# Turned edge attributes on the vector engine in layer one, and column numbers in a freed PSUM bank in all layers

## The diff under test

In layer one, the transposed attributes of the first four quads go to bank 5, and those of later quads to the last 128 columns of bank 6, which a sum (257 columns) leaves free. VectorE instead of ScalarE copies them to `at`. The transpose of quad Q+4 moves from behind the sums of quad Q to between its third and fourth sum; its copy stands between the third and the fourth flush of that quad. Bank 4 holds the column numbers from before layer one on, and all three layers compare against it.

```diff
+        column_numbers = bank[4][:, 0:P]
+        turned_attr = bank[6][:, 3 * P:4 * P]
@@ ScalarE
-                def copy_attr(Q, h, n):
-                    act.wait_ge(S("rec_turned"), Q + 1)
-                    if due(Q - TURN + 1):
-                        act.wait_ge(S("projected"), Q - TURN + 1)
-                    if due(n * 16):
-                        act.wait_ge(S(f"at_moved{h}"), n * 16)
-                    a.activation(at[:, h, :], bank[4][:, h % 4 * P:(h % 4 + 1) * P], ACT.Copy).then_inc(S("attr_ready"), 1)
...
                 if l == 0:
                     for q in range(5):
                         pack_attr(q, q, 0)
-                        if q < 4:
-                            copy_attr(q, q, 0)
                 for Q in range(QB + 6):
                     if Q < QB:
                         relu(Q, Q % TURN)
-                    if l == 0 and Q + 4 < QB:
-                        copy_attr(Q + 4, (Q + 4) % TURN, (Q + 4) // TURN)
                     if l == 0 and Q + 5 < QB:
                         pack_attr(Q + 5, (Q + 5) % TURN, (Q + 5) // TURN)
@@ TensorE
-                def turn(Q):
-                    if Q >= 4:
-                        pe.wait_ge(S("attr_ready"), Q - 3)
+                def turn(Q, place):
                     pe.wait_ge(S("attr_packed"), Q + 1)
-                    m.transpose(bank[4][:, Q % 4 * P:(Q % 4 + 1) * P], attc[:, Q % 2, :], ident).then_inc(S("rec_turned"), 1)
+                    m.transpose(place, attc[:, Q % 2, :], ident).then_inc(S("rec_turned"), 1)
...
                             pe.wait_ge(S("flushed_b"), l * TB + max(0, tile - 1))
+                        if l == 0 and k == 3 and Q + 4 < QB:
+                            turn(Q + 4, turned_attr)
                         m.matmul(bank[5 + tile % 2][:, :AC], oneh[:, Q % 2, k, :], msg[:, Q % 2, k, :], start=True, stop=True)\
                             .then_inc(S("summed"), 1)
                 if l == 0:
                     for q in range(4):
-                        turn(q)
+                        turn(q, bank[5][:, q * P:(q + 1) * P])
...
                         sums(Q)
-                    if l == 0 and Q + 4 < QB:
-                        turn(Q + 4)
@@ VectorE
+            st.did(v.tensor_copy(column_numbers, iota))
...
-                if l == 1:
-                    dve.wait_ge(S("attr_ready"), QB)
-                    st.run(v.tensor_copy(bank[4][:, :P], iota))
...
-                column_numbers = bank[4][:, :P] if l else iota
+                def copy_attr(Q):
+                    h = Q % TURN
+                    dve.wait_ge(S("rec_turned"), Q + 1)
+                    if Q >= TURN:
+                        dve.wait_ge(S("projected"), Q - TURN + 1)
+                        dve.wait_ge(S(f"at_moved{h}"), Q // TURN * 16)
+                    v.tensor_copy(at[:, h, :], turned_attr).then_inc(S("attr_ready"), 1)
...
+                if l == 0:
+                    for q in range(4):
+                        dve.wait_ge(S("rec_turned"), 4)
+                        v.tensor_copy(at[:, q, :], bank[5][:, q * P:(q + 1) * P]).then_inc(S("attr_ready"), 1)
...
                         flush_B(Q - 1, 2, wins)
+                        if l == 0 and Q + 3 < QB:
+                            copy_attr(Q + 3)
                         flush_B(Q - 1, 3, wins)
```

## What the kernel has to compute

```python
def _gcn_forward(x, edge_index, edge_type, edge_attr, weights, roots, biases, edge_w, edge_b):
    src, dst = edge_index                     # 100000 edges, 3125 nodes
    ew = edge_attr @ edge_w + edge_b          # 32 attributes -> 256
    rel_masks = [(edge_type == i) for i in range(3)]
    inv_cnt = [1 / max(segment_sum(m, dst), 1) for m in rel_masks]
    for l in range(3):
        residual = x
        msg = relu(x[src] * ew)
        out = 0
        for i in range(3):
            h = segment_sum(msg * rel_masks[i][:, None], dst) * inv_cnt[i][:, None]
            out = out + h @ weights[l, i]
        out = out + x @ roots[l] + biases[l]
        x = residual + relu(out)
    return x
```

## Baseline

| | |
|---|---|
| time, median of 3 runs | 5961.54 us (5959.02 to 5963.64) |
| profiled execution | 5950.92 us, span 5949.1 us |
| busy, whole span: PE, DVE, ACT, POOL | 4487.4, 4196.2, 2286.6, 4087.5 us |
| stretch of layer one (2350 to 3472 us): busy PE, DVE, ACT, POOL | 799.39, 772.42, 392.97, 824.05 us |
| stretch of layer two (3480 to 4580 us): the same | 795.71, 759.32, 342.50, 810.09 us |
| granted PE clock in these two stretches | 0.95, 0.94 |

### Profiler output for the unedited kernel

The page is one execution under the profiler, slowest core; times in us unless marked ns, Lnnn a source line. Parts: engine busy times, 40 slices in busy tenths (PEclk is TensorE's granted clock), DMA queues, the critical chain, the costliest instruction groups (busy, mean ns, idle before and its releaser), DMA issues.

```text
span 5949.1 us, 89553 instructions
## 1 busy us (share of the span) xinstructions
PE 4487.4 (75%) x25082; PEld 2797.4 (47%) x25082; DVE 4196.2 (71%) x9654; ACT 2286.6 (38%) x5880; POOL 4087.5 (69%) x4202
## 2 busy tenths in 40 slices
PE   6459987899888876777777767777776777777787
PEld 2135544666666644444444434444444444444455
DVE  8789986777777654666766757777675777777734
ACT  0038875555555523333333323333332223232321
POOL 1467777777777777777777757777776777777700
PEclk9579998888898888999999989999999999999979
DMA  5011111434333313444444434444444444445400
GB/s 149 19 40 29 29 26 37 108 107 107 106 102 101 93 35 111 135 135 129 133 133 131 134 104 139 139 138 139 139 139 117 137 139 138 140 138 140 137 25 22
DMA packets 445005, 624.93 MB, mean 105 GB/s; under 512 B 97099, under 2 KB 330261, under 8 KB 444564
## 3 DMA queue, kind: packets, MB, share of 16 engines
q0 software_dynamic: 187648, 457.52, 27.7%
q1 hardware_dynamic: 250164, 159.14, 9.5%
q10 hardware_dynamic: 6754, 2.96, 0.2%
HBM read 556.32 MB, written 62.94 MB: 104 GB/s over the span
## 4 chain that ended last, share of the span: by engine, by line
PE 25%; DVE 14%; issue 11%; POOL 10%; ACT 2%; DVEq 2%; DMA 1%; POOLq 0%; ACTq 0%; SPq 0%
PE banks L1173 13%; DVE acc_mem L1692 6%; POOL sort_mem L623 6%; DVE z_mem L1835 5%; PE banks L1203 4%; POOL recB_d L581 3%; PE banks L1161 2%; PE banks L1106 1%; PE banks L1116 1%; DMA sort_mem<-x_d,x_mem 1%; DVEq L1681 1%; DVEq L1692 1%; ACT z_mem L809 1%; PE banks L1158 1%; PE banks L1193 1%
## 5 line engine op out<-in xcount | busy, mean ns | idle before, releaser
L623 POOL DMA_INDIRECT sort_mem<-x_d,x_mem x2568 | 2454.3, 956 | 877.7 <-issue 764.3
L1173 PE MATMUL banks<-z_mem 128*128 128x257 f32 x5136 | 1567.7, 430 | 903.9 <-DVE acc_mem L1692 766.8
L1173 PEld LDWEIGHTS banks<-z_mem 128*128 128x128 f32 x5136 | 850.5, 199 | 1601.3 <-ACT z_mem L809 718.4
L1692 DVE TENSOR_TENSOR acc_mem<-acc_mem,banks 128x257 f32 x2568 | 1081.8, 421 | 556.0 <-PE banks L1173 383.0
L809 ACT ACTIVATE z_mem<-z_mem 128x512 f32<-128x512 f32 x1284 | 768.8, 628 | 1375.6 <-DVE z_mem L1835 1375.6
L1835 DVE TENSOR_TENSOR z_mem<-banks,sort_mem 128x512 f32<-128x512 f32 x1284 | 825.4, 685 | 412.3 <-PE banks L1161 301.6
L581 POOL DMA_INDIRECT recB_d<-acc_mem,sort_mem x680 | 708.6, 1042 | 410.6 <-DVE sort_mem L1423 205.4
L590 POOL DMA_INDIRECT acc_mem<-h_d,xnt_mem x808 | 798.3, 988 | 246.1 <-issue 235.5
L1049 PE MATMUL banks<-acc_mem,xnt_mem 128*128 128x257 f32 x1616 | 579.3, 483 | 44.0 <-DVE acc_mem L1635 41.8
L1635 DVE SCALAR_TENSOR_TENSOR acc_mem<-acc_mem,z_mem,banks 128x257 f32 x808 | 386.7, 479 | 114.8 <-PE banks L1049 100.4
L1161 PE MATMUL banks<-z_mem,x_mem 32*128 32x256 f32 x5136 | 422.1, 404 | 0.0
(11 more groups left out here) (355 smaller groups left out, 5714.1 us busy)
## 6 DMA issues: line engine op xcount, KB each, us to landing
x_mem<-recB_d SPq DMA_DIRECT2D x642, 68.0 KB
sort_mem<-x_d,x_mem POOLq DMA_INDIRECT x2568
x_mem<-at_d SPq DMA_DIRECT2D x428, 64.0 KB
at_d<-x_mem SPq DMA_DIRECT2D x214, 64.0 KB
acc_mem<-h_d,xnt_mem POOLq DMA_INDIRECT x808, 2.8
x_mem<-x_d SPq DMA_DIRECT2D x100, 128.0 KB, 2.5
acc_mem<-in_edge_attr SPq DMA_DIRECT2D x40, 312.5 KB
recB_d<-acc_mem SPq DMA_DIRECT2D x3, 3672.0 KB, 26.1
```

The source lines that it names most:

```text
L623: pool.indirect_dma_start(out=xg[h % XG][:, k, :], out_offset=None, in_=x_ds[l % 2], in_offset=bass.IndirectOffsetOnAxis(ap=reci[h][:, k, ...
L1173: m.matmul(bank[5 + tile % 2][:, :AC], oneh[:, Q % 2, k, :], msg[:, Q % 2, k, :], start=True, stop=True)\
L1692: v.tensor_tensor(a_, a_, bank_[:, :AC], ALU.add).then_inc(flushed, 1)
```

## On the chip

The edit saved 1.1% of the run time.

The changed kernel took 5892.47 us (median of 4 runs, 5890.24 to 5908.08) against 5962.59 us before: 70 us less by the medians. The ratio is 0.9887 with a 95% interval of 0.9871 to 0.9903, which is 67 us less (58 to 77).

A forecast was written before the change was run, and what follows sets the result against it. The prediction took GpSimd's gathers to set the pace, with a ceiling of 48 us; 24 us from shorter gathers plus 12 from waits made 36 us gained, with VectorE's additions mostly hidden: 5926 us, range 5909 to 5950.

The forecast's parts named there:

- the two mechanisms: Layer one: comparison from SBUF lengthens gathers, 974 against 946 ns (24 us); ScalarE's copy chains consecutive quads' sums (waits, 24 us).
- the additions: VectorE in layer one: copy about 0.28 us and transpose delay some 0.27 us a quad, mostly hidden under 5.0 us.
- only half of the waits: Waits of GpSimd and its chain in layer one: half of 24 us counted as gained by relieving ScalarE, 12 us.
- the 48 us: Ceiling of the gain: layer one's 856 gathers at layer two's pace, 0.057 us less each.
- the comparison's price: Gathers in layer one beside the comparison reading both operands from SBUF: 856 x 28 ns = 24 us gained.

## Looking back

### Why the prediction was wrong

**The main cause of the gain.** In layer one of the old kernel two limits met. GpSimd's gathers were lengthened by a comparison on VectorE that reads both operands from SBUF, and ScalarE, which runs in order, had to copy the transposed attributes before it could do the next ReLU, while the transpose stood behind the last sum of the quad before. So the sums of one quad held back the ReLU, and thereby the sums, of the next. The timeline of the old kernel shows one round of this chain, from transpose through copy, ReLU, first and third sum to the next transpose, in 4.77 us; the two rounds before it took 5.47 and 5.02.

```profile
2825.19 0.27 PE L1145 MATMUL banks<-ident,z_mem 128*128 128x128 f32 x1
2825.50 0.28 ACT L795 ACTIVATE x_mem<-banks 128x128 f32<-128x128 f32 x1 [2.77 <-PE banks L1145]
2826.35 1.15 ACT L809 ACTIVATE z_mem<-z_mem 128x512 f32<-128x512 f32 x2
2827.08 1.11 PE L1173 MATMUL banks<-z_mem 128*128 128x257 f32 x4 [0.96 <-ACT z_mem L809]
2828.96 1.16 PE L1173 MATMUL banks<-z_mem 128*128 128x257 f32 x4 [0.77 <-DVE acc_mem L1692]
2829.96 0.27 PE L1145 MATMUL banks<-ident,z_mem 128*128 128x128 f32 x1
```

The change takes away both limits at once. Layer one fell from 1155.2 to 1099.1 us, 1100.5 in a second trace, and the whole kernel from 5962.6 to 5892.5 us. Of the 56 us of layer one, 23 are shorter gathers (856 at 947 instead of 974 ns), 23 are waits between gathers that are gone (0.305 instead of 0.332 us each), and 10 are a shorter gap at the layer's end.

**Right: the two mechanisms, and that the additions hide.** With nothing changed but that ScalarE copies one quad later (and TensorE waits for that copy), layer one was 27.3 us and the kernel 35 us faster, and GpSimd's idle time per gather fell from 0.33 to 0.305 us: the chain through ScalarE was real. With the move made but the comparison left on SBUF, layer one was 39.6 us longer than with the full change, and the gathers took 996 ns instead of 947: the comparison's cost was real. The prediction added 0.55 us a quad to VectorE's 4.10 for its new copy and the shifted transpose, 4.65 in all. They cost 0.08: VectorE's wait for the sums grew by 0.07 us, and the copy fell into a gap between two flushes that was there before. Measured as the 4.10 us were, a quad took 4.18, well below the 5.0 us of its four gathers.

**Wrong: the step that only half of the waits would be gained.** The forecast was 36 us less, 24 from shorter gathers and 12 from waits; the kernel took 70 us less. The prediction had split the difference between layer one's and layer two's pace, 48 us, into 24 for shorter gathers and 24 for waits, and credited half of the latter, with nothing in the profile for that half. All of it came: after the change GpSimd's idle time per gather is that of layer two, 0.305 us. Up to the last gather layer one took 46 us less instead of the 36 forecast. The prediction's own rows spoke for it: once ScalarE is free, VectorE's quad lies well under the gathers' 5.0 us, and nothing it named was left to hold the other half back.

**Wrong: the 48 us were taken as the ceiling.** They priced only the 856 gathers. A layer also has an end, where GpSimd waits from the last gather until the last windows are stored. That gap was 38.07 us in layer one before and is 28.23 now (24.6 and 25.7 in the one after layer two). It goes with ScalarE's place in the chain, because the sums then no longer lag behind the gathers: with ScalarE's copy one quad later it was 28.49 us, with the comparison alone moved 41.16. These 10 us were in the trace and not in the sum. With them the traces account for 56 us.

**Wrong in part: the comparison's price was taken as fixed.** 856 x 28 ns = 24 us was its price on the old order of work, and between the two kernels the gathers did shrink by 23 us. But the price depends on the order of the other work. With the copies moved and the comparison still on SBUF the gathers are lengthened by 49 ns on average, not 28, and layer one gained only 16.5 us; the comparison's move on top of that gave 39.6. The traces show why. Of 856 gathers, 115 lasted over 1.0 us there, 1.31 us on average; in the kernel before it was 79, 1.25 us on average. Which gathers are hit goes by the moment at which they begin beside the comparison (the table in the last section), and every change of the order shifts these moments. On the other side, with the comparison from PSUM on the old order the gathers were 25 ns shorter and the kernel 0.54% slower; that run also delayed the transpose by 0.11 us, so it prices nothing. And a fill that costs GpSimd 19 us in all lengthened layer one by 8 us in the old kernel and by 17 to 18 in the new.

**Open.** The ratios of whole runs say 67 us less (58 to 77), and 59 (46 to 73) when repeated, by medians 70 and 63; the traces place 56 and 55 of them in layer one and nothing behind it. What is left of the difference lies ahead of layer one, which the eight traces reach between 2336.4 and 2350.0 us, or in the choice of executions: the profiled run of the old kernel was 12 us below its median, and the kernel before varied from 5941 to 5990 us in one series. So some of the distance to the forecast may be chance. No run was made with the comparison moved and the banks' order otherwise as before, since engines that share a bank need waits between them, and none with ScalarE's later copy and the comparison from PSUM together. So it isn't tested whether the 24 us of the comparison would have come through as long as the chain stood.

The Trainium skill bears on two of these points. Its page "SBUF — State Buffer", section "Who interferes with whom", says that a `tensor_tensor` with both inputs in SBUF contends with GpSimd's reads, and that the order of issue decides who blocks. The runs agree: gathers took 996 and 974 ns on average in the kernels with the comparison from SBUF and 947 in the one with an operand in PSUM, and the lengthened ones are those that began after the comparison (the table in the last section). The same section infers that such an operation doesn't slow the writing of descriptors; these gathers, which take their indices from SBUF, were slowed by up to 0.51 us beside it, so the measurement decides for this kind of DMA. Whether it is the reading of the indices that is held up isn't shown. The page "PSUM — Partial Sum Buffer", section "PSUM bank collisions raise a hardware error", says that two engines that access the same 32 partitions of one bank at the same time raise an error, even at disjoint columns. No run here shows such a collision. In the code the copy from bank 6 stands behind the third flush, which waits for all four sums of the quad, so TensorE is done with that bank.

### What to carry to other kernels

When two limits lie close to each other, as 5.1 us of gathers a quad and a chain of 4.8 to 5.5 us here, price them together: what one is worth depends on what else is in the way, as a fill that cost 8 us before the change and 17 to 18 after it shows. Look for an engine that runs in order and has an early consumer's work queued behind a late producer's result; here, copying one quad later gave 27 of the 56 us by itself. And when a stage speeds up, count its end too, where the lagging engines catch up.

### What the runs showed of the hardware

A fill of 128x128 float32 between two gathers occupied GpSimd for 0.22 us in the profile and cost 0.09 us, because the gap ahead of the next gather shrank from 0.30 to 0.17 us.

A gather lengthened by VectorE's comparison took up to 1.46 us where it takes 0.95, but only for some overlaps. The table counts all gathers of layer one that overlapped a comparison with both operands in SBUF, in three traces: the kernel before, the move with the comparison left on SBUF, and ScalarE's copy one quad later.

| the gather began | gathers | it took |
|---|---|---|
| before the comparison | 353 | 0.94 to 0.96 us |
| 0 to 0.04 us after it began | 50 | 0.94 to 0.95 us, but for one of 1.46 |
| 0.04 to 0.5 us after | 279 | 1.01 to 1.46 us, each of them lengthened |
| 0.5 to 0.6 us after | 30 | 0.94 to 0.99 us |
| later | 15 | 0.94 to 0.95 us |

The 279 all ended 1.50 to 1.51 us after the comparison began, whenever they themselves had begun, which is 0.82 us after the comparison's end (it takes 0.68). So it looks as if they stood still until the comparison was over. Of the 543 gathers that overlapped a comparison with one operand in PSUM, in the two traces of the changed kernel, none took more than 0.95 us. Where a gather began up to 0.04 us after the comparison and wasn't lengthened, it was the comparison that took longer, 0.73 us in the middle, as in this pair of the kernel with the copies moved:

```profile
2827.93 0.75 DVE L1815 TENSOR_TENSOR z_mem<-iota,x_mem 128x512 f32<-128x512 f32 x1
...
2827.97 0.95 POOL L625 DMA_INDIRECT sort_mem<-x_d,x_mem  x1 [0.30 <-issue]
```

There the comparison took 0.75 us instead of 0.68. So within a few hundredths of a microsecond either the one or the other is held up.

The copy of 128x128 float32 on VectorE took 0.28 us by itself and nothing when it stood between two flushes: the second flush began 0.56 us after the first (2510.99, 2511.55), and in layer two of the kernel before, without a copy, two flushes took as long (0.97 us for both, against 0.98).
